# Global attention with the exponentials as moving side, its block mask inside the score product

## The diff under test

`global_weighted` now holds the values stationary (32 columns a chunk) and moves 512 tokens of `pg`; four chunks write the four groups of 32 rows of one bank, so the result has the feature as row. The sums come from eight more products with ones, into the same groups of another bank, and a small product adds one where a sum would be zero. The reciprocal of the sums times the gate is copied to every feature's row by two products with `repl`. The local result is transposed instead of the sum, and the output projection works on pairs of tiles. The gate is computed by row (feature) for all 512 tokens, stored to memory, read back for the global stage, and transposed for the local one. The block mask of both score products comes from eight more rows of `gkd` and `qs`; the latter are filled by a transfer behind the local attention.

```diff
-    below = np.where(np.arange(NB)[:, None] > (lm // M)[None, :], 0.0, NEG)
-    selg[2 * H:2 * H + NB] = below[:, None, None, :]
     tab["selg"] = selg.reshape(P, -1)
     oh = np.zeros((P, L))
-    oh[2 * H:2 * H + NB] = np.arange(L)[None, :] // S == np.arange(NB)[:, None]
-    oh[0:NB] = oh[2 * H:2 * H + NB]
+    oh[0:NB] = np.arange(L)[None, :] // S == np.arange(NB)[:, None]
     tab["onehot"] = oh
     gm = np.zeros((P, NL))
-    gm[0:NB] = below
+    gm[PARTS:ROWS] = np.where(np.arange(NB)[:, None] > (lm // M)[None, :], 0.0, NEG)
     tab["gmask"] = gm
+    ones32 = np.zeros((P, 2, 32))
+    for e in range(2):
+        ones32[p, e, HQ * e + p // NL] = 1.0
+    tab["ones32"] = ones32.reshape(P, -1)
+    repl = np.zeros((P, 2, P))
+    for e in range(2):
+        for col in range(P):
+            repl[32 * (col // 32) + HQ * e + col // DH % HQ, e, col] = 1.0
+    tab["repl"] = repl.reshape(P, -1)
+    spare = np.zeros((P, P))
+    spare[PARTS] = 1.0
+    spare[PARTS + 1:ROWS] = p % 32 >= 2 * HQ
+    tab["spare"] = spare
...
-          "gate": (1280, 32), "lm": (1312, 768), "lm_out": (2080, 256), "l2t_q": (2336, 256),
-          "l2t_out": (2592, 256), "lm_kv": (2848, 512), "out": (3360, 256)}
-W_TOTAL = 3616
+          "gate": (1280, P), "lm": (1408, 768), "lm_out": (2176, 256), "l2t_q": (2432, 256),
...
-        gz = sb("gz", [P, 2, T * H])
-        gate = sb("gate", [P, B, 2, T * H])
+        ngb = sb("ngb", [P, 1])
+        gate = sb("gate", [P, B, T * H])
...
-        gkd = sb("gkd", [PARTS, 2, C8, HQ, NL], BF16)
-        gvd = sb("gvd", [P, 2, C8, GV])
+        gkd = sb("gkd", [P, 2, C8, HQ, NL], BF16)
+        gvd = sb("gvd", [P, 2, C8, 32])
...
-        og = flat[:, 0:512].rearrange("p (a d) -> p a d", a=2)
-        oT = flat[:, 512:1024].rearrange("p (a d) -> p a d", a=2)
-        olr = flat[:, 1024:3072].rearrange("p (a t d) -> p a t d", a=2, t=T)
-        pg = flat[:, 3072:5120].rearrange("p (a q) -> p a q", a=4)
+        pg = flat[:, 0:C8 * L].rearrange("p (c q) -> p c q", c=C8)
+        oT = flat[:, 4096:5120].rearrange("p (k q) -> p k q", k=KC)
         gnm = flat[:, 5120:5120 + T * H].rearrange("p (t h) -> p t h", t=T)
-        grec = flat[:, 5248:5248 + 2 * H].rearrange("p (a h) -> p a h", a=2)
+        rr = flat[:, 5248:5248 + L]
+        olr = arena[:, 2048:4096].rearrange("p (a t d) -> p a t d", a=2, t=T)
+        gTr = w0[:, :, :].rearrange("p k n -> p (k n)")[:, 0:2 * L].rearrange("p (a q) -> p a q", a=2)
...
+            def gates_out(b):
+                sp.wait_ge(gate_ready, 3 * b + 1)
+                sp.dma_start(g_s[b], gz).then_inc(g_out, 16)
+
+            def blocks_in(b):
+                sp.wait_ge(st_ps, 16 * (b + 1))
+                sp.dma_start(qs[PARTS:ROWS, b, :, :], onehot[:, :].unsqueeze(1).broadcast_to([NB, C8, L]))\
+                  .then_inc(onehot_in if b + 1 < B else onehot_last, 16)
...
-                    act.wait_ge(gate_z, b + 1)
-                    act.activation(gz[:, 1, :], gz[:, 0, :], ACT.Exp, scale=-1.0).then_inc(gate_e, 1)
+                    act.wait_ge(gate_ps, b + 1)
+                    if b:
+                        act.wait_ge(g_out, 16 * b)
+                        act.wait_ge(gate_t, b)
+                    else:
+                        act.wait_ge(c_ones, 7)
+                    act.activation(gz, bank[J0][:, :], ACT.Exp, scale=-1.0, bias=ngb[:, 0:1]).then_inc(gate_e, 1)
...
             def global_exp(b, c):
                 act.wait_ge(sgt, b * C8 + c + 1)
-                n = b * C8 + c
-                if n >= 4:
-                    act.wait_ge(gpv, n - 3)
-                act.activation(pg[:, c % 4, :], bank[c % 2][:, :], ACT.Exp, scale=SCALE).then_inc(gexp, 1)
-
-            def turned_out(b, t):
...
-            def gate_input(b):
-                dve.wait_ge(gate_ps, b + 1)
-                if b:
-                    dve.wait_ge(gate_e, b)
-                dve.tensor_tensor(gz[:, 0, :].rearrange("p (t h) -> p t h", t=T),
-                                  bank[J0][:, 0:T * H].rearrange("p (t h) -> p t h", t=T),
-                                  row("gate").unsqueeze(1).broadcast_to([P, T, H]), ALU.add).then_inc(gate_z, 1)
-
             def gate_output(b):
                 dve.wait_ge(gate_e, b + 1)
-                step(dve.tensor_scalar(gate[:, b, 0, :], gz[:, 1, :], 1.0, None, ALU.add))
-                step(dve.reciprocal(gate[:, b, 1, :], gate[:, b, 0, :]))
-                dve.tensor_scalar(gate[:, b, 0, :], gate[:, b, 1, :], -1.0, 1.0, ALU.mult, ALU.add)\
-                   .then_inc(gate_ready, 1)
+                step(dve.tensor_scalar(gz, gz, 1.0, None, ALU.add))
+                dve.reciprocal(gz, gz).then_inc(gate_ready, 1)
+
+            def gate_rows(b):
+                dve.wait_ge(gate_t, b + 1)
+                src = bank[J0][:, :].rearrange("p (t j r) -> p t j r", t=T, j=4)
+                dst = gate[:, b, :].rearrange("p (t e j i) -> p t e j i", t=T, e=2, j=4)
+                for e in range(2):
+                    dve.tensor_scalar(dst[:, :, e, :, :], src[:, :, :, 4 * e:4 * e + 4], -1.0, 1.0, ALU.mult,
+                                      ALU.add).then_inc(gate_ready, 1)
...
-            def global_out(b, t):
-                dve.wait_ge(gpv, b * C8 + C8)
-                gvw = bank[2 + t][:, :].rearrange("p (c j) -> p c j", c=C8)
-                step(dve.tensor_scalar(grec[:, 0, :].rearrange("p (c i) -> p c i", c=C8), gvw[:, :, 32:36],
-                                       SUM_EPS, None, ALU.max))
-                step(dve.reciprocal(grec[:, 1, :], grec[:, 0, :]))
-                step(dve.tensor_tensor(grec[:, 1, :], grec[:, 1, :], gate[:, b, 1, t * H:(t + 1) * H], ALU.mult))
-                if b * T + t >= 2:
-                    dve.wait_ge(o_t, b * T + t - 1)
-                dve.tensor_tensor(og[:, t % 2, :].rearrange("p (c i d) -> p c i d", c=C8, i=HQ),
-                                  gvw[:, :, 0:32].rearrange("p c (i d) -> p c i d", i=HQ),
-                                  grec[:, 1, :].rearrange("p (c i) -> p c i", c=C8).unsqueeze(3)
-                                  .broadcast_to([P, C8, HQ, DH]), ALU.mult).then_inc(og_ready, 1)
-
-            def onto_x(b, t):
-                i = b * T + t
-                dve.wait_ge(y_ps, i + 1)
-                dve.wait_ge(xb, i + 1)
-                dve.tensor_tensor(x[:, i, :], bank[J0][:, D:2 * D], x[:, i, :], ALU.add).then_inc(x_new, 1)
+            def global_rows(b):
+                dve.wait_ge(gpv, 2 * b + 2)
+                if b:
+                    dve.wait_ge(rep, 2 * b)
+                step(dve.reciprocal(rr, bank[WS][:, :]))
+                dve.wait_ge(ol_in[b % 2], 32 * (b // 2 + 1))
+                dve.tensor_tensor(rr, rr, gTr[:, b % 2, :], ALU.mult).then_inc(rr_ready, 1)
+
+            def global_out(b, k):
+                dve.wait_ge(rep, 2 * b + k + 1)
+                if b:
+                    dve.wait_ge(y_ps, 2 * b)
+                if k == 0:
+                    dve.wait_ge(ol_t, 2 * b + 2)
+                dve.tensor_copy(oT[:, k, :], bank[WS][:, :]).then_inc(oT_ready, 1)
+                dve.wait_ge(oT_ready, 6 * b + 3 * k + 1)
+                dve.tensor_tensor(oT[:, k, :], oT[:, k, :], bank[VB[k]][:, :], ALU.mult).then_inc(oT_ready, 1)
+                dve.wait_ge(oT_ready, 6 * b + 3 * k + 2)
+                dve.tensor_tensor(oT[:, k, :], oT[:, k, :], bank[OL[k]][:, :], ALU.add).then_inc(oT_ready, 1)
+
+            def onto_x(b, p):
+                i = b * T + 2 * p
+                dve.wait_ge(y_ps, 2 * b + p + 1)
+                dve.wait_ge(xb, i + 2)
+                dve.tensor_tensor(x[:, i:i + 2, :], bank[VB[p]][:, :].rearrange("p (t d) -> p t d", t=2), x[:, i:i + 2, :],
+                                  ALU.add).then_inc(x_new, 1)
...
                     attend_out(B + b + 1, 0, J1, roT)
+                global_rows(b)
+                if more:
                     attend_out(B + b + 1, 1, J1, roT)
                     token_linear(b + 1, J1)
+                global_out(b, 0)
+                if more:
                     landmarks_kv(b + 1, J1)
+                global_out(b, 1)
+                if more:
                     keys_headed(b + 1, J1)
-                global_out(b, 0)
-                global_out(b, 1)
-                for t in range(T):
+                for p in range(2):
                     if more:
-                        global_max(b + 1, t)
-                    if t + 2 < T:
-                        global_out(b, t + 2)
-                    onto_x(b, t)
+                        global_max(b + 1, 2 * p)
+                    onto_x(b, p)
+                    if more:
+                        global_max(b + 1, 2 * p + 1)
...
+                for k in range(KC):
+                    ins = mm(bank[J0][:, :], wcol("gate", k), xnT[:, k, :], k == 0, k == KC - 1)
+                ins.then_inc(gate_ps, 1)
+
+            def gates_turned(b):
+                pe.wait_ge(gate_ready, 3 * b + 1)
```

(157 more changed lines are left out.)

97 lines of the change are left out of this document (53 added, 44 removed).

## What the kernel has to compute

```python
gk, gv = jnp.split(lmf @ w_lm_kv + b_lm_kv, 2, axis=-1)
gk, gv = map(_split_heads, (gk, gv))
tok_blk = jnp.repeat(jnp.arange(Nb), S)
g_mask = tok_blk[:, None] > blk[None, :]
ga = _masked_softmax(jnp.einsum('bhqd,bhkd->bhqk', q, gk) * scale, g_mask)
out_global = jnp.einsum('bhqk,bhkd->bhqd', ga, gv)
gate = jax.nn.sigmoid(x @ w_gate + b_gate)
gate = gate.transpose(0, 2, 1)[..., None]
out = (1.0 - gate) * out_local + gate * out_global
out = out.transpose(0, 2, 1, 3).reshape(B, L, D)
return out @ w_out + b_out
```

## Baseline

| | before |
|---|---|
| median of 3 runs | 1319.24 us (1316.58 to 1325.01) |
| profiled execution | 1319.6 us, span 1317.8 us |
| TensorE matmul busy | 1091.3 us, 83% |
| VectorE busy | 647.2 us, 49% |
| ScalarE busy | 408.8 us, 31% |
| GpSimd busy | 379.2 us, 29% |
| mean granted clock of TensorE | 0.848 |

### Its profile

One profiled execution on the slowest core, in us unless ns is written; L12 is line 12 of the kernel. 1 busy time (PEld: TensorE's weight loads), 2 busy tenths in 40 slices (PEclk: granted clock), 3 DMA queues, 4 the chain that ended last, 5 costly groups with the idle time before them and its releaser, 6 DMA issues.

```text
span 1317.8 us, 21969 instructions
## 1 busy us (share of the span) xinstructions
PE 1091.3 (83%) x7380; PEld 734.0 (56%) x7477; DVE 647.2 (49%) x1409; ACT 408.8 (31%) x911; POOL 379.2 (29%) x384
## 2 busy tenths in 40 slices
PE   1879898987898898868679999984676999999991
PEld 1345555556574665655346666652466566666660
DVE  4354646554625344248575333336886644333334
ACT  2415353544221120123123333331322333333330
POOL 1545545474000000001671222221211072222220
PEclk9979998997855555558899999996877899999996
DMA  9800000101100000053552111113100131111116
GB/s 321 198 1 5 10 9 9 49 10 33 46 0 16 1 17 0 0 170 132 181 191 66 60 60 56 56 45 99 33 29 20 56 125 52 60 60 56 56 49 199
DMA packets 56703, 86.85 MB, mean 66 GB/s; under 512 B 6400, under 2 KB 43136, under 8 KB 56512
## 3 DMA queue, kind: packets, MB, share of 16 engines
q1 hardware_dynamic: 34560, 53.40, 13.0%
q0 software_dynamic: 6816, 18.65, 4.0%
q10 hardware_dynamic: 15264, 13.94, 3.9%
HBM read 48.68 MB, written 37.30 MB: 65 GB/s over the span
## 4 chain that ended last, share of the span: by engine, by line
PE 24%; issue 13%; DVE 8%; POOL 6%; DMA 4%; ACT 1%; SPq 1%; DVEq 0%; POOLq 0%; ACTq 0%
PE bank L2147 20%; POOL slots_y L1672 3%; POOL slots_x L1659 3%; PE bank L2243 2%; DMA stage<-in_we 1%; DMA gat<-slots_y 1%; PE bank L2204 1%; DVE work L1547 1%; DVE wl L1966 1%; DVE x L2043 1%; PE bank L2157 1%; DVE xnb L1882 1%; POOL place_i L1666 1%; DVE wh L1960 1%; DVE st L1860 1%
## 5 line engine op out<-in xcount | busy, mean ns | idle before, releaser
L1989 DVE TENSOR_TENSOR work<-bank,work 128x512 f32<-128x512 f32 x110 | 75.9, 690 | 255.6 <-ACT work L1748 255.5
L2147 PE MATMUL bank<-wl,xh 128*128 (+1 forms) x438 | 169.3, 387 | 3.7 <-issue 1.0
L1672 POOL DMA_INDIRECT slots_y<-work,place_i x78 | 76.6, 983 | 270.7 <-ACT work L1761 266.0
L2147 PE MATMUL bank<-wh,xh 128*128 (+1 forms) x386 | 149.3, 387 | 0.1
L2147 PE MATMUL bank<-wh,xl 128*128 (+1 forms) x440 | 133.0, 384 | 0.0
L2147 PE MATMUL bank<-wh,hTh 128*128 (+1 forms) x440 | 121.0, 275 | 9.5 <-DVE hTl L1993 9.5
L2147 PE MATMUL bank<-wh,hTl 128*128 (+1 forms) x440 | 121.3, 276 | 0.0
L2147 PE MATMUL bank<-wl,hTh 128*128 (+1 forms) x440 | 121.2, 275 | 0.0
L397 POOL TENSOR_SCALAR kd<-ks,cst 104x1024 bf16<-104x1024 bf16 x32 | 90.9, 2852 | 63.6 <-ACT ks L515 32.0
L1761 ACT ACTIVATE work<-bank 128x256 f32<-128x256 f32 x78 | 30.0, 384 | 222.9 <-PE bank L2147 211.6
L1748 ACT ACTIVATE work<-bank 128x512 f32<-128x512 f32 x110 | 65.3, 593 | 78.4 <-PE bank L2147 74.6
(11 more groups left out here) (257 smaller groups left out, 2122.1 us busy)
## 6 DMA issues: line engine op xcount, KB each, us to landing
stage<-in_we SPq DMA_DIRECT2D x27, 512.0 KB, 4.9
slots_x<-arena SPq DMA_DIRECT2D x1, 10023.0 KB, 46.6
xs<-slots_x ACTq DMA_DIRECT2D x78, 128.5 KB, 2.1
gat<-slots_y SPq DMA_DIRECT2D x32, 256.0 KB, 3.0
rows_s<-xnb SPq DMA_DIRECT2D x32, 128.0 KB, 2.9
xs<-rows_s ACTq DMA_DIRECT2D x28, 128.0 KB, 2.3
x<-in_x SPq DMA_DIRECT2D x4, 512.0 KB, 13.0
ol_s<-ol SPq DMA_DIRECT2D x16, 128.0 KB, 1.7
```

What stands on the lines that cost most here:

```text
L1672: pool.indirect_dma_start(slots_y, bass.IndirectOffsetOnAxis(ap=place_i[:, j:j + 1], axis=0), ysb[:, j % 2, :], None).then_inc(y_out[j % 2 ...
L1989: dve.tensor_tensor(hh[:, par, :], bank[U[par]][:, :], sg[:, par, :], ALU.mult).then_inc(h_ready, 1)
L2147: return pe.matmul(out, lhs, rhs, start=start, stop=stop, skip_group_check=True)
```

## Expected

TensorE's work and its clock were taken to bound the kernel where the change acts. Clock -36, batches +8 and gate +5 summed to 23 us less, 1296 us, range 1268 to 1326.

## Measured

Run time went down by 1.6%.

| | before | after |
|---|---|---|
| median, 4 runs each | 1322.12 us (1316.58 to 1330.71) | 1303.14 us (1300.67 to 1306.09) |
| ratio, 95% interval | | 0.9839 (0.9804 to 0.9875) |
| span of the profiled execution | 1317.8 us | 1304.3 us |
| mean granted clock of TensorE | 0.848 | 0.869 |
| busy TensorE / VectorE / ScalarE / GpSimd | 1091.3 / 647.2 / 408.8 / 379.2 us | 1065.9 / 667.6 / 405.8 / 367.5 us |

What follows compares the result with a forecast made beforehand.

Steps and rivals of the forecast that it cites:

- the clock: Global attention: 14 to 22 us a batch at the higher level in place of the lower, saving 28 to 44 us in four.
- narrow records: Global attention: 64 records with 36 moving columns removed per batch, 14 us less at the lower clock.
- mask: Global attention: eight 8-row mask matmuls removed per batch, about 0.43 us of stream each, 3.5 us less.
- new products: Global attention: 16 float32 matmuls of 512 columns added per batch, 7 to 11 us if the four column groups overlap well.
- replications: Global attention: two float32 replications added per batch, 3.5 us more.
- waits: Global attention: VectorE's longer chain (reciprocal, product, replications, three passes over oT) makes 6 us of new waits per batch.
- projection: Global attention: pairing the output projection gives about 2 us back per batch.
- 2 us more: Global attention: stated total of the terms per batch at an unchanged clock, about +2 us.
- 8 us longer: Global attention: about +2 us per batch at an unchanged clock, +8 us in all.
- The reciprocal of 512 columns: VectorE's chain in the global attention: at 6.2 ns a column, one reciprocal of 512 columns takes 3.3 us.
- the gate by rows: First stage: the gate's reciprocal over 512 columns adds some 5 us.

Runs made afterwards that it cites:

- the four edits that leave the numbers as they are: Changed kernel with one group's products behind each other (1300.46 us), 72 rows in the maxima product (1300.37), mask taken apart (1296.43), or longest wait filled (1299.00).

## Review

### Why the time fell by 1.6%, and where the prediction's sum was off

The forecast was 1296 us, and 1303 us was measured, against 1322 us before on the same runs: the direction and the size of the whole were met. The terms of the sum were not all met, and that the total came so near is in part luck: the clock gave less than forecast, the products cost less, and the sum had a slip. Its terms at an unchanged clock (narrow records 14 us less, mask 3.5 less, new products 7 to 11 more, replications 3.5 more, waits 6 more, projection 2 less) add up to between 3 us less and 1 us more a batch, where it wrote 2 us more. With its own terms it would have said about 1284 us.

**The main cause of the gain is that products in four column groups run side by side.** With the same products all put into one group, the kernel took 1343.0 us, 1.3% slower than before the change, where the change as made is 1.6% faster (about 3 us of this difference, an estimate, are eight small products that fill the other groups' rows). A set of four products of 512 float32 columns took 3.46 us in one group and 0.89 us in four, both at the full clock, a factor of 3.9; in four groups the first records of the four products start within 0.02 us. The forecast had counted 7 to 11 us a batch for the sixteen products, the author's estimate from 29 us over four groups (7.3 if they overlap wholly; no row of the kernel before shows groups side by side); they took 5.4 us, at mixed clock, and four sets of 1.7 us would be 6.8 us at the lower one. The 64 narrow records that they replace took 11.4 us in the third batch, with 14 us forecast. The difference, 6.0 us, is more than half of the 11.3 us by which TensorE's busy time fell in that batch.

**The clock gave back about 20 us, where 36 us were forecast.** This is the mis-sized term of the sum. The granted clock of a batch of the global stage rose from between 0.50 and 0.56 to between 0.66 and 0.71. The forecast said that 14 to 22 us of a batch would run at the higher level in place of the lower and save 7 to 11 us of it, half. No row that it names shows that half. In the third batch of the changed kernel the sixteen records of values and ones took 1.86 us at 1.00 and 3.57 at 0.50, so the time of the products themselves about halved. The higher level did come: it held for 20.5, 17.1, 17.1 and 13.7 us of the four batches, where the kernel before has 0, 6.8, 3.4 and 0, which is 14.5 us more a batch. The step that failed is the saving from it. TensorE was busy for only 43.7 us of those 68.3, against 8.0 us of 10.2 before, and part of its work there cannot shorten the batch: eight records of the next batch's attention run (485.56, 1.16 us) while VectorE is at the reciprocal (485.7, 3.36 us), and behind the projection VectorE's reductions set the pace (six waits for them in the third batch, 2.2 us).

The forecast read the rise of the clock in the kernel before (at 479.3 us of the span, until 482.7) as the work of a dense stream. The same order of records ran at 0.50 throughout in the first batch before (361.35 to 420.18), so no run shows what raises it.

In the third batch, where the level is full from 480.7 to 490.9 and from 508.0 to 514.8 us of the span, it gives back about 6.5 us against the same kinds of record at the lower clock: 1.7 on the products with values and ones, 0.8 on two pairs of scores, 0.9 on eight transposes, 0.5 on the products of the token attention ahead of them, 0.9 on a replication, 1.7 on the output projection. By the same count the four batches make some 26 us, and the kernel before had about 6 us of that already. That makes about 20 us in all (an estimate from these rows), a bit over half of the forecast.

The higher clock alone does not make the gain: with all products in one group the full level held for 27.3 us of each of the first three batches, more than after the change, and the kernel was slower than before. With eight filler products in the longest wait the clock stayed up for longer in three of the four batches (13.7, 13.7, 10.2 and 10.2 us at the first long rise, against 10.2, 10.2, 10.2 and 6.8 in the changed kernel), yet the time stayed where it was (1299.0 us, inside the uncertainty); in the second batch the output projection then ran at the lower level for longer, 6.28 us against 5.39.

**At an unchanged clock the stage became about 4 us shorter, where the forecast had it 8 us longer.** The global stage took 217.0 us before and 193.2 after. Without the clock's 20 us about 4 us are left as a gain (an estimate). The products cost less than forecast, the slip in the sum goes the same way, and together they made up for the clock.

**The new waits were met: 6 us a batch.** The time of the third batch outside TensorE's busy time rose from 6.4 to 12.1 us. The reciprocal of 512 columns took 3.36 us, 3.3 forecast from those of 8 and 32 columns. In the third batch TensorE waits 3.12 us for it and the gate's product. With a copy there instead (the result then not normalised) that wait is 0.45 us, the stage is 10.8 us shorter in four batches, and the kernel takes 1292.3 us. So half of what TensorE saved in a batch is given to waits for VectorE, and the reciprocal is the largest single piece of them.

**The mask in the extra rows of q and k gave nothing that can be measured.** The forecast credited 3.5 us a batch, with 0.43 us of stream for a mask product. No row shows that for these products: in the kernel before the next product starts 0.53 us after one (398.95 and 399.48); 0.43 us is the distance of its score products of 512 columns at the lower clock (423.45 and 423.88). With the mask's own products put back, and 72 rows in the product of the maxima as before the change, the kernel took 1296.4 us, if anything less; with the 72 rows alone it took 1300.4 us, and the stage is 188.4 us in both. Two things ate the credit. Where the maxima are found, VectorE sets the pace (reductions of 0.65 us each, with an addition of 0.68 us between them, and TensorE still waits 0.48 us with the mask products back), so a mask product of TensorE stands in their shadow. And the product of the maxima went from 72 to 64 rows, next to products of 104: their starts are 0.54 us apart at the lower clock, and 0.42 with 72 rows again, in sixteen places a batch. With 64 rows the weights of a product were loaded only when it started (474.57 in the changed kernel, both); with 72 they were loaded during the one before (423.06, for a product at 423.48). Each change between 64 and 104 rows cost 0.11 us; why the load came late was not shown. With 72 rows alone the stage was 4.8 us shorter, but the whole, 1300.4 us, is not clear of 1303.1.

**The first stage lost 3.4 us** (the global stage began at 364.8 us of the span, at 361.4 before), 5 forecast for the gate by rows. No run took this apart.

**What stays open.** Behind the global stage, in code that the change leaves alone, six profiled executions (before, after and the four edits that leave the numbers as they are) took between 739.0 and 746.4 us, and the one of after is at the upper end. So the profiled span shows 13.5 us where the medians show 19, and differences of 5 us between the edits can't be resolved. Why the clock rises 12 to 15 us into a batch and once more at the end of the projection was not tried. The clock's 20 us are a count over rows; no run held the clock still.

### What to carry to other kernels

Where a product's stationary side needs only 32 columns, let the long side move and put four products into the four column groups: here they cost the time of one (0.89 us for four, against 3.46 us one after another). Count with it the reciprocal and other passes that a result by row needs over the full width (here 3.36 us, and 0.69 for each of the six passes over `oT`), and place other work in front of the waits that they make, or shorten them; filler for the clock's sake gave nothing that could be measured here (1299.0 us against 1303.1). When a higher clock is part of the forecast, count only the time in which TensorE is busy and sets the pace (here it was busy for 43.7 of the 68.3 us at the full clock). Before taking an operation off TensorE, look at whether the engine behind it sets the pace in that stretch (here, with 72 rows, the stage took 188.4 us with the mask's own products and without), and compare the starts when the row counts of alternating products change: 72 beside 96 or 104 rows ran 0.11 us a product faster than 64 beside 104 at the lower clock (0.43 and 0.54 us).

### What the runs showed that was not expected

- The order of products among column groups did not matter here: two products of one group behind each other, four times over, took 3.6 us for eight, as did four and four in different groups. In the trace the value records of all four groups start (475.31 to 476.21) ahead of the first record with ones (477.02), though the program has one between them. So a product that waited for its group did not hold up the next group's.
- Alternating products of 64 and 104 rows cost 0.11 us a change over 72 and 104 (0.54 us from start to start); 72 and 96, and 72 and 104, followed each other at 0.42 to 0.43 us for 512 columns at the lower clock (0.50), with each weight load during the product before.
- The same saving, 0.11 us at each of 16 places in a batch, moved the second batch by 0.3 us and the third by 3.4 us (with 72 in place of 64 rows): what a saving of TensorE work was worth went with where the clock rose (mean granted clock 0.67 in both second batches, 0.71 against 0.67 in the third).
